# Neighbour sums of a graph network: whole adjacency tiles in four buffers, with the split of the features in the same stage

**Profile.** The page is one execution under the profiler, slowest core; times in us unless marked ns, Lnnn a source line. Parts: engine busy times, 40 slices in busy tenths (PEclk is TensorE's granted clock), DMA queues, the critical chain, the costliest instruction groups (busy, mean ns, idle before and its releaser), DMA issues. The chain is left out here.

```text
span 7625.2 us, 198769 instructions
## 1 busy us (share of the span) xinstructions
PE 6050.6 (79%) x49346; PEld 4575.7 (60%) x49347; DVE 4472.0 (59%) x13823; ACT 2351.1 (31%) x4895; POOL 3065.2 (40%) x3216
## 2 busy tenths in 40 slices
PE   0488888888888568898888888849429999994867
PEld 0366666666666346666666666537219999984756
DVE  5466666666666556666666666641345666654111
ACT  0144444444444124444444444300003333330000
POOL 0276666666666256666666666600000000000000
PEclk9999999999999689999999999969558999986979
DMA  1244444444344144443433443329002211213848
GB/s 40 64 97 96 104 97 97 97 96 96 95 97 104 32 94 101 97 98 96 96 97 96 105 98 95 82 84 321 8 0 76 71 72 67 76 51 122 292 140 281
DMA packets 794730, 768.08 MB, mean 101 GB/s; under 512 B 389381, under 2 KB 730157, under 8 KB 782133
## 3 DMA queue, kind: packets, MB, share of 16 engines
q1 hardware_dynamic: 672791, 583.75, 26.6%
q0 software_dynamic: 102400, 105.06, 7.7%
q10 hardware_dynamic: 19488, 78.68, 2.7%
HBM read 678.14 MB, written 88.81 MB: 101 GB/s over the span
## 5 line engine op out<-in xcount | busy, mean ns | idle before, releaser
L661 POOL DMA_INDIRECT gat_rows<-rows_scr,gat_idx x3200 | 3059.6, 956 | 1779.1 <-issue 1261.0
L864 PE MATMUL gat_counts<-adj_hot_key,adj_hot_lo 128*128 128x392 bf16 x2416 | 809.2, 336 | 355.9 <-DVE adj_hot_key L705 211.4
L802 ACT ACTIVATE gat_weightsT<-gat_tps 128x512 f32<-128x512 f32 x800 | 478.0, 598 | 1815.2 <-PE gat_tps L914 1802.0
L705 DVE TENSOR_SCALAR adj_hot_key<-adj_iota_key,adj_winbase,adj_key 128x392 bf16<-128x392 int16 x2416 | 972.2, 402 | 0.0
L704 DVE TENSOR_SCALAR adj_hot_lo<-adj_iota_lo,adj_low 128x128 bf16<-128x128 int16 x2416 | 636.6, 263 | 564.6 <-issue 561.9
L904 PE MATMUL gat_sps<-gat_relu,gat_att 128*128 128x256 f32 x3200 | 907.3, 406 | 0.0
L864 PEld LDWEIGHTS gat_counts<-adj_hot_key,adj_hot_lo 128*128 128x128 bf16 x2416 | 231.2, 96 | 1054.2 <-DVE adj_hot_key L705 581.7
L921 PE MATMUL gat_aps<-gat_rows,gat_weightsT 128*128 128x65 f32 x6400 | 804.1, 269 | 0.0
L921 PEld LDWEIGHTS gat_aps<-gat_rows,gat_weightsT 128*128 128x128 f32 x6400 | 778.5, 192 | 0.0
L788 ACT ACTIVATE gat_weights<-gat_masked,gat_newtop 128x512 f32<-128x512 f32 x800 | 577.4, 722 | 621.2 <-DVE gat_newtop L755 611.1
L1319 PE MATMUL at_o<-at_v,at_wt 128*128 128x65 f32 x4802 | 694.6, 292 | 70.6 <-DVE at_wt L1374 68.9
(11 more groups left out here) (321 smaller groups left out, 8174.5 us busy)
## 6 DMA issues: line engine op xcount, KB each, us to landing
gcn_sum_adj<-adj_scr SPq DMA_DIRECT2D x686, 224.0 KB, 4.0
gat_dstb<-dst_scr SPq DMA_DIRECT2D x800, 128.0 KB
gat_ea<-in_ea SPq DMA_DIRECT2D x800, 128.0 KB
gin_sum_adj<-adj_scr SPq DMA_DIRECT2D x343, 224.0 KB, 4.0
at_adj<-adj_scr SPq DMA_DIRECT2D x49, 1568.0 KB, 6.6
adj_scr<-adj_tiles ACTq DMA_DIRECT2D x48, 1568.0 KB
gat_rows<-rows_scr,gat_idx POOLq DMA_INDIRECT x3200
gat_xr<-xr_scr SPq DMA_DIRECT2D x1600, 24.0 KB
```

Source lines behind the costliest of these rows:

```text
L661: pool.indirect_dma_start(rows[:, u, c, 0:ROW], None, rows_d, bass.IndirectOffsetOnAxis(ap=idx[:, u, c:c + 1], axis=0)).then_inc(s_g[u], 16)
L705: dve.tensor_scalar(plan.hot_key[:, slot, :], plan.iota_key[:], plan.winbase[:, bass.ds(w, 1)], plan.key[:, bass.ds(c, 1)], ALU.add, ALU.i ...
L864: return pe.matmul(bank[:, 0:WD * NT], plan.hot_lo[:, slot, :], plan.hot_key[:, slot, :], start=start, stop=False)
```

**Timings so far.**

- time, median of 3 runs: 7623.14 us (7619.7 to 7624.69)
- time of the profiled execution: 7626.92 us
- its span: 7625.2 us
- TensorE (PE) busy in the span: 6050.6 us, 79%
- VectorE (DVE) busy: 4472.0 us, 59%
- ScalarE (ACT) busy: 2351.1 us, 31%
- GpSimd (POOL) busy: 3065.2 us, 40%
- DMA, mean over the span: 101 GB/s
- L1021, matmuls of the sums of layer 1: x2401, first and last start 5097.5 and 5344.7 us
- L1021, matmuls of both sums of layer 3: x4802, 6982.0 to 7598.2 us
- L1009, transfers of pieces: x343 and x686, 224.0 KB each, median 4.0 us from issue to landing

**Computes.**

```python
neigh = jax.ops.segment_sum(features[src], dst, num_segments=N_NODES)      # layer 1, once

norm = dinv[src] * dinv[dst]                                               # layer 3, for h @ W1 and h @ W2
msg = h[src] * norm[:, None]
out = jax.ops.segment_sum(msg, dst, num_segments=n_nodes)
```

**Change tried.**

`propagate` gets four buffers, each for a whole adjacency tile, and one transfer per tile. TensorE waits once for each tile and hands a buffer back when its 49 matmuls are done. The loops of all engines have a body of four tiles instead of two. The split of the features moves from its own stage into the VectorE program of `propagate`; TensorE waits for it with a semaphore, and the first transfers don't.

```diff
-def propagate(nc, k, tag, adj_d, parts, out, deg):
-
-    PIECE = 7
-    NPC = NT // PIECE
-    s_in = [k.sem(f"{tag}_in{j}") for j in range(NPC)]
-    s_mm, s_st, s_out, s_use = (k.sem(tag + x) for x in ("_mm", "_staged", "_out", "_used"))
+def propagate(nc, k, tag, adj_d, src, parts, out, deg, scale=None):
+
+    HOLD = 4
+    s_in = [k.sem(f"{tag}_in{j}") for j in range(HOLD)]
+    s_parts, s_mm, s_st, s_out = (k.sem(tag + x) for x in ("_parts", "_mm", "_staged", "_out"))
     W = 3 * D + 1
+    LEFT = NT % HOLD
     with ExitStack() as own:
-        adj = k.sb(tag + "_adj", [P, NPC, PIECE * P], BF16, own)
+        adj = k.sb(tag + "_adj", [P, HOLD, NT * P], BF16, own)
+        rest = k.sb(tag + "_rest", [P, NT, D], F32, own)
...
         @block.sync
         def _(sp):
-            with sp.Fori(0, NT) as t:
-                for c in range(NPC):
-                    sp.wait_ge(s_use, t * NPC + (c + 1))
-                    sp.dma_start(adj[:, c, :], adj_d[bass.ds(t, 1), :, c * PIECE * P:(c + 1) * PIECE * P]).then_inc(s_in[c], 16)
+
+            def tile(t, b):
+                sp.wait_ge(s_mm, t + 1)
+                sp.dma_start(adj[:, b, :], adj_d[bass.ds(t, 1), :, :].rearrange("a p f -> (a p) f")).then_inc(s_in[b], 16)
+
+            with sp.Fori(0, NT // HOLD) as i:
+                for b in range(HOLD):
+                    tile(i * HOLD + b, b)
+            for b in range(LEFT):
+                tile(NT - LEFT + b, b)
 
         @block.tensor
         def _(pe):
-            pe.sem_inc(s_use, NPC)
-
-            def tile(t, b):
+            pe.sem_inc(s_mm, HOLD)
+            pe.wait_ge(s_parts, 1)
+
+            def tile(t, turn, b):
                 pe.wait_ge(s_st, t + 1)
-                for c in range(NPC):
-                    pe.wait_ge(s_in[c], t * 16 + 16)
-                    for j in range(PIECE):
-                        hi = c * PIECE + j
-                        last = pe.matmul(banks[b][:, 0:W], adj[:, c, j * P:(j + 1) * P], parts[:, hi, :],
-                                         start=(hi == 0), stop=(hi == NT - 1))
-                    last.then_inc(s_use, 1)
-
-            with pe.Fori(0, NT // 2) as i:
-                for b in range(2):
-                    tile(i * 2 + b, b)
-            tile(NT - 1, 0)
+                pe.wait_ge(s_in[b], turn * 16 + 16)
+                pe.nop(nofuse=True)
+                for hi in range(NT):
+                    last = pe.matmul(banks[b % 2][:, 0:W], adj[:, b, hi * P:(hi + 1) * P], parts[:, hi, :],
+                                     start=(hi == 0), stop=(hi == NT - 1))
+                last.then_inc(s_mm, 1)
+
+            with pe.Fori(0, NT // HOLD) as i:
+                for b in range(HOLD):
+                    tile(i * HOLD + b, i, b)
+            for b in range(LEFT):
+                tile(NT - LEFT + b, NT // HOLD, b)
...
         @block.vector
         def _(dve):
+            if scale is not None:
+                dve.tensor_tensor(src[:], src[:], per_node(scale), ALU.mult)
+                dve.drain()
+            dve.memset(parts[:, :, 3 * D:3 * D + 1], 1.0)
+            split3(dve, src[:], lambda j: parts[:, :, j * D:(j + 1) * D], rest[:])
             dve.sem_inc(s_out, 2)
+            dve.sem_inc(s_parts, 1)
...
-        to_parts(nc, k, "gcn1", h, parts, scale=dinv)
-        propagate(nc, k, "gcn1_sum", adj_d, parts, z, None)
+        propagate(nc, k, "gcn1_sum", adj_d, h, parts, z, None, scale=dinv)
```

More of the change, by code:

```diff
@@ L1034, in tile @@
             def tile(t, b):
-                act.wait_ge(s_use, t * NPC + 2 * NPC)
+                act.wait_ge(s_mm, t + (HOLD + 1))
                 act.wait_ge(s_out, t + 1)
[L1037 to L1042, removed]
+                act.activation(stage[:, b % 2, :], banks[b % 2][:, 0:W], ACT.Copy).then_inc(s_st, 1)
+            with act.Fori(0, NT // HOLD) as i:
+                for b in range(HOLD):
+                    tile(i * HOLD + b, b)
+            for b in range(LEFT):
+                tile(NT - LEFT + b, b)
         @block.vector
         def _(dve):
+            if scale is not None:
[3 more added lines that the diff above has]
+            split3(dve, src[:], lambda j: parts[:, :, j * D:(j + 1) * D], rest[:])
             dve.sem_inc(s_out, 2)
+            dve.sem_inc(s_parts, 1)
             def tile(t, b):
+                b = b % 2
                 dve.wait_ge(s_st, t + 3)
@@ L1055, in tile @@
                                   tmp[:, b, :], ALU.add).then_inc(s_out, 1)
[L1057 to L1075, removed]
+            with dve.Fori(0, NT // HOLD) as i:
+                for b in range(HOLD):
+                    tile(i * HOLD + b, b)
+            for b in range(LEFT):
+                tile(NT - LEFT + b, b)
 @phase
@@ L1516, in build @@
         dinv = k.sb("dinv", [P, NT + 1])
-        to_parts(nc, k, "gin", h, parts)
-        propagate(nc, k, "gin_sum", adj_d, parts, z, deg)
+        propagate(nc, k, "gin_sum", adj_d, h, parts, z, deg)
         gin_input(nc, k, z, h, eps_sb)
@@ L1540, in build @@
         degree_scale(nc, k, deg, dinv)
-        to_parts(nc, k, "gcn1", h, parts, scale=dinv)
-        propagate(nc, k, "gcn1_sum", adj_d, parts, z, None)
+        propagate(nc, k, "gcn1_sum", adj_d, h, parts, z, None, scale=dinv)
         gcn_output(nc, k, z, h, dinv)
         mlp(nc, k, "gcn_mlp", z, ins["gcn_w1"], P, ins["gcn_w2"], 0, h, ident)
-        to_parts(nc, k, "gcn2", h, parts, scale=dinv)
-        propagate(nc, k, "gcn2_sum", adj_d, parts, z, None)
+        propagate(nc, k, "gcn2_sum", adj_d, h, parts, z, None, scale=dinv)
         gcn_output(nc, k, z, h, dinv, vec["gcn_b2"], x)
```

**After the run.** New time over old: 0.985, so faster.

| | before | after |
|---|---|---|
| time, median (4 runs each) | 7621.42 us | 7505.2 us (7501.56 to 7508.16) |
| ratio, 95% interval | | 0.985 [0.9833, 0.9867] |
| time of the profiled execution | 7626.92 us | 7501.56 us |
| its span | 7625.2 us | 7499.0 us |
| first to last start of matmuls, layer 1's pass | 247.2 us | 206.7 us |

The kernel became 116 us faster. These rows answer to the earlier trace rows: busy time by stretch of the three passes after the change, and of the steady middle of the first (columns PE, PEld, DVE, ACT, POOL, granted clock, DMA share, GB/s).

The account below looks back on a forecast made before the run. Adjacency transfers were taken to bound propagation, with TensorE the limit afterwards. Each pass: 198.5 + 1.6 slow beginning + 0.3 start + 2.5 waits, about 203 us instead of 251; 7623 - 3 x 48 = 7479 us, range 7462 to 7508.

Parts of the forecast that it names:

- propagation is bound by the transfer: In the three propagation passes of about 248 us, adjacency transfers at 314 to 316 GB/s take about 5.07 us a tile; TensorE waits.
- longer rows raise the rate: Adjacency transfers: rows of 12,544 bytes instead of 1,792 move 410 to 418 GB/s, as in attention, 3.9 us a tile.
- TensorE becomes the limit: In the passes after the change, TensorE at 4.05 us a tile sets the time, just above the transfer's 3.9 us.
- 4.05 us a tile: TensorE's time per tile in the passes, estimated between 4.21 us and pure streaming; 49 tiles make 198.5 us.
- 4.21 us a tile: Alternative case for the passes: TensorE keeps its earlier pace of 4.21 us a tile, and the kernel takes 7503 us.
- 2.5 us for single waits on late transfers: Allowance in each pass of some 2.5 us for TensorE's waits on late transfers, part of about 203 us.
- 3 x 48: Gain of the three serial passes, each from 251 to about 203 us after the split: 144 us in all.
- The head start: At each pass's beginning, four tiles load under the split, hiding the first transfers; before, the first matmul starts 3.4 us after it.
- The way to come out slower: Four-tile loop body doubles TensorE's code; 4.5 us instruction stalls in 12 turns add 54 us a pass, about 7641 us; slower: 0.02.

**Why the prediction was right in its total and wrong in its cause.**

**What the change did.** The main cause of the gain is that more adjacency data lies ready, and not that it is carried in longer rows. Before, seven buffers held one tile. A buffer was busy 0.52 us from first to last matmul start, its next load was issued 0.41 us after the last start, and its first matmul began 4.06 us after that issue (medians over layer 1's pass). This makes 4.99 us, and the pass took 247.2 / 49 = 5.05 us a tile: the tile time was the round trip of one buffer. TensorE by itself needs 49 x 85.6 ns = 4.2 us. Engines that were full would let transfers land later when more are under way; with fourteen buffers the median landing in layer 1's pass was 4.1 us (4.0 before), while the rate rose from 316 to 365 GB/s. The kernel before with nothing changed but fourteen of these small buffers took 7519.75 us instead of 7625.36 us; the changed kernel with the old rows of 1,792 bytes took 7504.1 us, as long as with rows of 12,544 bytes; and with long rows but only two whole-tile buffers it took 7739.45 us, longer than before the change.

The fourteen small buffers took 105.9 us from the three passes, the whole change 120.5 us. The rest goes with the queue that issues the transfers: with fourteen buffers it issued 343 in 210.3 us without waiting for TensorE, so it set the 213.6 us of that pass, while the changed kernel has only 49 to issue in a pass.

**The step that failed: "propagation is bound by the transfer", and longer rows raise the rate.** It was read from a DMA share of 0.95 to 0.96 at 316 GB/s beside 410 to 418 GB/s for whole-tile loads in attention. Both numbers were right and the inference was not. The share sums the time of packets, which overlap: the same short rows showed a share of 1.06 at 379 GB/s when four tiles lay ahead, and 402 GB/s when TensorE took only 21 of 49 blocks. A busy share near one with at most seven loads in flight did not tell that no more could be moved. The sign that it was a round trip was in the profile: 4.0 us from issue to landing for each piece, plus 0.6 us of its seven matmuls, plus the release, is the time of a tile. By the cause that was forecast, long rows in two buffers would have brought the gain too, and that kernel came out slower than before. The Trainium skill, page "DMA: Bandwidth & Descriptors", section "Bandwidth", tells of 425 GB/s for one transfer of 16 MB and of 341 GB/s for one of 1 MB. The 426 GB/s for long rows agrees with the first; that 224 KB transfers still reached 402 GB/s shows that with enough of them in flight the size of one counts for little.

**Right: TensorE becomes the limit.** With no transfers beside its matmuls, a pass took 208.2 us, against 206.7 to 208.1 us with them; with 42 of 49 blocks it fell to 182.8 us.

**Mis-sized: 4.05 us a tile.** It was put between the densest stretch (49 weight loads in 4.21 us) and pure streaming, on the ground that six of seven waits go. The waits cost almost nothing: the spacing is 85.6 ns, 4.20 us a tile, and was already there in the dense stretch. That is 49 x 0.15 = 7 us a pass more than forecast. The prediction had named this case, with 4.21 us a tile and 7503 us, and it is the one that came. The Trainium skill, page "TensorE: Matmul & The Clock Gate", section "Wait — 56ns, not 53.3ns?", gives N / 2.4 GHz + 2.5 ns for N columns at full clock, 82.9 ns for 193. The trace agrees where rows of the moving operand lie 448 bytes apart (83.3 ns) and not at the 386 bytes of this kernel (85.6 ns); there the measurement decides.

**The 2.5 us for single waits on late transfers** were not needed: no gap of over 200 ns is left in any pass. So from the end of the split a pass took 207.3, 208.7 and 207.7 us, where 203 had been forecast, and the three passes gave 3 x 43 us and not 3 x 48.

**The head start** hides the first landing, as forecast: the first matmul starts 0.6 us after the split instead of 3.3 us. With the split in its own stage again it starts 7.0 us after, as the meeting of the engines and the landing of a whole tile come first, and the kernel took 7510.45 us, which its scatter doesn't separate from the changed kernel.

**The total.** Forecast 7479 us, measured 7505.2 us, inside the range of 7462 to 7508, near its upper end. The gain of 144 us fell short by 28 us. Some 15 of them are the passes, which gave 128.6 us from the end of the split to the last matmul. Some 2 are the unchanged code between layer 1's pass and layer 3's split. The last 10 are the difference between the two profiled executions, whose spans are 126 us apart, and the medians, which are 116 us apart.

That the wrong cause did no harm to the total is luck. The change made the rows longer and the buffers deeper at once, and with either of the causes TensorE sets the time afterwards, so the sum came out of the measured 248 us before and TensorE's pace after, and not out of the rate of the transfers.

**The way to come out slower**, a loop body of four tiles that stalls at each of its 12 turns, did not happen: in layer 1's pass the weight loads fill 206.56 of 207 us.

**What to carry to other kernels.**

Before putting a wait on a transfer down to bandwidth, add up one buffer's round trip: use, release, issue, landing. If the sum is the period of the loop, more buffers help and larger transfers may hurt, since a large one is released late and lands late: two buffers of 1.6 MB did worse than seven of 224 KB. When the buffers suffice, add up the issues: 343 of 0.61 us were as long as the pass, and fewer, larger transfers in enough buffers lift that limit. A DMA share near one is no proof of saturation; the rate that the same transfers reach with a consumer that takes less is.

**What the runs showed of the hardware.**

- Transfers from device memory to SBUF with rows of 1,792 bytes sustained 402 GB/s, and with rows of 12,544 bytes 426 GB/s, with buffers for four tiles and a TensorE that took only 21 of the 49 blocks of each.
- The queue of SyncE issued a small transfer every 0.58 us (median) in the loop with fourteen buffers, where it waited for nothing, and every 0.52 us in the loop with four whole-tile buffers; 0.33 us of it is the issuing instruction itself.
- The spacing of 128-row matmuls with 193 bf16 columns at full clock depends on how the rows of the moving operand lie: 85.6 ns at a distance of 386 bytes, 83.3 ns at 448 bytes. Transfers into SBUF beside them change nothing (85.6 ns with and without). By the pass of 201.6 us the changed kernel would gain from the wider rows 5 to 6 us a pass, an estimate; as a kernel of its own this wasn't run.
